# Second attention period: row maxima of the first and seventh head pairs placed earlier, last k projection moved to the values' bank, last v projection whole in one place

## What was changed

At the end of the first period the last sequence's k is projected into bank VAL instead of M_BANKS[1]; the first attention output goes through W_o with all its products of the high part first, waiting for the low part only then (until now used in the last period only); and both tiles of the last v are projected there, where one of them used to follow in the second period. In its place there the second period has four matmuls without use. ScalarE copies that v after the second head instead of the fourth. The first `max_pair` of the second period goes ahead of the matmuls without use and of h2's transposes, in the same step of the loop, and VectorE's `h2T_whole(0)` follows the first two row maxima. The seventh `max_pair` (n = 12) goes right behind the sixth, ahead of the third group of values. ScalarE's load of the Gelu table, in every period but the first, goes ahead of `copy_o(i, 1)` instead of behind it.

```diff
 # ScalarE, in the period's loop over heads and behind it
-                    if i == 1 and n == 3:
+                    if i == 1 and n == 1:
                         copy_v(B - 1, ACC)
+                if i >= 1:
+                    table(ACT.Gelu_apprx_tanh)
                 copy_o(i, 1)
                 c = i - 1
                 if i == 0:
                     copy_negmax(1)
                     oT_high(0)
                     q_high(B - 1, ACC)
-                    k_high(B - 1, M_BANKS[1])
+                    k_high(B - 1, VAL)
                 else:
-                    table(ACT.Gelu_apprx_tanh)
                     if i + 1 < B:
                         copy_negmax(i + 1)
...
 # VectorE
-                if i == 1:
-                    h2T_whole(0)
                 for n in range(NH):
                     if i + 1 < B:
                         row_max(i + 1, n)
-                    if i >= 2 and n == 1:
+                    if i >= 1 and n == 1:
                         h2T_whole(i - 1)
...
-                    k_low(B - 1, M_BANKS[1])
+                    k_low(B - 1, VAL)
...
 # TensorE: max_pair, project_o, h2_transpose
-                if n == 0 and b == 2:
-                    pe.wait_ge(k_lo, B)
...
             def project_o(i):
                 pe.wait_ge(oT_hi, i + 1)
                 pe.wait_ge(oT_lo, i + 1)
-                if i == 0:
-                    pe.wait_ge(w_lo, 1)
...
-            def project_o_last():
-
-                i = B - 1
+            def project_o_high_first(i):
+
                 pe.wait_ge(oT_hi, i + 1)
+                if i == 0:
+                    pe.wait_ge(w_lo, 1)
                 for t in range(TT):
                     for k in range(KT):
                         for w in range(2):
...
             def h2_transpose(a):
                 pe.wait_ge(h2_ready, a + 1)
+                if a == 0:
+                    pe.wait_ge(k_lo, B)
...
 # TensorE, the loop over pairs
+                    if i == 1 and n == 4:
+                        max_pair(i + 1, 0)
                     if i == 1 and n in (2, 4):
                         keep_busy(M_BANKS[2], 6)
                     if i == 1 and n == 4:
                         h2_transpose(a)
-                    if i == 1 and n == 6:
                         pe.wait_ge(v_ready, B)
                         keep_busy(ACC, 8)
-                    if i < 2 and n >= LAG:
+                    if i == 0 and n >= LAG:
                         max_pair(i + 1, n - LAG)
+                    if i == 1 and n >= 6:
+                        max_pair(i + 1, n - 4)
+                    if i == 1 and n == NH - 2:
+                        max_pair(i + 1, NH - 4)
...
                     if i == 1 and n == 0:
-                        project_v(B - 1, ACC, (1,))
+                        keep_busy(M_BANKS[2], 4)
...
-                if i < 2:
+                if i == 0:
                     max_pair(i + 1, NH - LAG)
                 values(i, SET - 1, 0)
                 values(i, SET - 1, 1)
                 if i < 2:
                     max_pair(i + 1, NH - LAG + 2)
...
                     o_back(0)
-                    project_k(B - 1, M_BANKS[1])
-                    project_o(0)
+                    project_k(B - 1, VAL)
+                    project_o_high_first(0)
                     pe.wait_ge(q_lo, B)
-                    project_v(B - 1, ACC, (0,))
+                    project_v(B - 1, ACC)
                     continue
...
                 else:
-                    project_o_last()
+                    project_o_high_first(i)
                     mlp_in(a, 3, 1)
```

## What the kernel has to compute

```python
# adapter, with weights made for each sequence
down = relu(einsum('bld,bnd->bln', x, Wd + dWd) + bd)
x = x + einsum('bln,bdn->bld', down, Wu + dWu) + bu
# block: 16 heads of 16, softmax attention, then an MLP 256 -> 1024 -> 256
h = layernorm(x) * g1 + b1
q, k, v = split(h @ W_qkv.T + b_qkv)
attn = softmax(q @ k.T / sqrt(16))
x = x + ((attn @ v) @ W_o.T + b_o) * a1
h = layernorm(x) * g2 + b2
x = x + (gelu(h @ W_f1.T + b_f1) @ W_f2.T + b_f2) * a2
```

## The kernel as it stood

| | |
|---|---|
| median of 3 runs | 324.48 us (324.34 to 324.57) |
| profiled execution, its own time | 324.58 us |
| its span in the profile | 322.8 us |
| TensorE busy | 300.2 us, 93% |
| VectorE busy | 205.2 us, 64% |
| ScalarE busy | 204.0 us, 63% |
| GpSimd busy | 109.5 us, 34% |
| chain that ended last | PE 79%, DMA 11%, DVE 3%, ACT 3%, issue 2% |
| the second period's stretch, 128.30 to 154.90 us | 26.60 us, TensorE busy 26.58 us, granted clock 1.00 |
| the third period's, 154.90 to 180.26 us | 25.36 us, TensorE busy 25.32 us, granted clock 1.00 |

### Its profile

One profiled execution on the slowest core, in us unless ns is written; L12 is line 12 of the kernel. 1 busy time (PEld: TensorE's weight loads), 2 busy tenths in 40 slices (PEclk: granted clock), 3 DMA queues, 4 the chain that ended last, 5 costly groups with the idle time before them and its releaser, 6 DMA issues.

```text
span 322.8 us, 6672 instructions
## 1 busy us (share of the span) xinstructions
PE 300.2 (93%) x2644; PEld 236.1 (73%) x2644; DVE 205.2 (64%) x420; ACT 204.0 (63%) x410; POOL 109.5 (34%) x100
## 2 busy tenths in 40 slices
PE   0599789999999899999999999999999999999995
PEld 0132228978889668769779878978978968978995
DVE  0022217766998876786985986885795796631852
ACT  0322104567676883769769778877876966986570
POOL 5000625565353460670251232233143134053220
PEclk9979999999999999999999999999999999999999
DMA  7999999958965325423025025014204302001010
GB/s 282 422 423 421 419 398 399 412 220 280 362 246 197 133 84 177 201 81 119 2 71 193 0 67 175 26 57 134 75 18 151 97 2 67 2 3 66 2 35 33
DMA packets 17743, 52.89 MB, mean 164 GB/s; under 512 B 2080, under 2 KB 4768, under 8 KB 14256
## 3 DMA queue, kind: packets, MB, share of 16 engines
q1 hardware_dynamic: 17712, 52.46, 44.5%
HBM read 41.82 MB, written 10.50 MB: 162 GB/s over the span
## 4 chain that ended last, share of the span: by engine, by line
PE 79%; DMA 11%; DVE 3%; ACT 3%; issue 2%; SPq 1%; POOL 1%; DVEq 0%; POOLq 0%; ACTq 0%
PE PS L1015 41%; PE PS L1231 9%; PE PS L1211 7%; DMA ring<-wdelta_in 6%; PE PS L1180 6%; PE PS L1379 3%; DMA wqkv_f<-wqkv_in 3%; PE PS L1048 3%; PE PS L1270 2%; DMA base<-base_in 2%; PE PS L1041 1%; PE PS L1030 1%; PE PS L1195 1%; DVE negmax L833 1%; PE PS L1189 1%
## 5 line engine op out<-in xcount | busy, mean ns | idle before, releaser
L833 DVE TENSOR_REDUCE negmax<-PS 128x2 f32<-128x512 f32 x128 | 81.9, 686 | 13.1 <-PE PS L1180 12.5
L690 ACT ACTIVATE probs<-PS 128x512 f32<-128x512 f32 x128 | 68.6, 601 | 28.0 <-PE PS L1211 27.9
L398 POOL TENSOR_TENSOR rs<-ve,neghalf 128x2 f32<-128x2 f32 x16 | 13.8, 863 | 89.5 <-DVE ve L758 87.7
L1015 PE MATMUL PS<-wf_hi,g_hi 128*128 128x256 f32 x128 | 38.2, 299 | 0.3 <-DVE g_lo L744 0.3
L1015 PE MATMUL PS<-h2T_hi,wf_hi 128*128 128x256 f32 x124 | 37.7, 304 | 0.0
L1379 PE MATMUL PS<-ring,hbd 128*32 128x512 f32 x128 | 26.5, 698 | 11.1 <-DMA base<-base_in 10.2
L1015 PE MATMUL PS<-wf_lo,g_hi 128*128 128x256 f32 x128 | 36.2, 283 | 0.0
L1015 PE MATMUL PS<-wf_hi,g_lo 128*128 128x256 f32 x128 | 36.1, 282 | 0.0
L1015 PE MATMUL PS<-h2T_lo,wf_hi 128*128 128x256 f32 x124 | 35.0, 282 | 0.0
L1015 PE MATMUL PS<-h2T_hi,wf_lo 128*128 128x256 f32 x124 | 35.0, 282 | 0.0
L1231 PE MATMUL PS<-probs,v_all 128*32 128x256 f32 x512 | 33.0, 384 | 0.0
(11 more groups left out here) (148 smaller groups left out, 677.0 us busy)
## 6 DMA issues: line engine op xcount, KB each, us to landing
ring<-wdelta_in SPq DMA_DIRECT2D x15, 1024.0 KB, 17.5
qk_scr<-qk_parts SPq DMA_DIRECT2D x7, 1024.0 KB, 6.2
q_stack<-qk_scr SPq DMA_DIRECT2D x24, 256.0 KB, 3.2
k_stack<-qk_scr SPq DMA_DIRECT2D x24, 256.0 KB, 3.5
wf_f<-wf_in SPq DMA_DIRECT2D x2, 1024.0 KB, 12.9
a<-a_scr SPq DMA_DIRECT2D x8, 256.0 KB, 3.3
out<-X SPq DMA_DIRECT2D x7, 256.0 KB, 2.6
ring<-wdelta_in SPq DMA_DIRECT2D x2, 512.0 KB, 20.0
```

The source lines that it names most:

```text
L398: pool.tensor_tensor(rs[:, :], ve[:, :], neghalf[:, :], ALU.pow).then_inc(rs_ready, 1)
L690: act.activation(probs[s % 2][:, j].rearrange("p t q -> p (t q)"), bank(s_bank(i, n)), ACT.Exp, scale=DH ** -0.5).then_inc(exp_done, 1)
L833: dve.tensor_reduce(negmax[:, :, r * NE * G + e * G + g], bank2(banks[n % len(banks)] if banks else max_bank(b, n)), AX.X, ALU.max, negate ...
L1015: m = pe.matmul(out_, lhs[a], rhs[c], start=first and i == 0 and a == c == 0, stop=last and i == n - 1 and a == 1, **kw)
```

## Expected

The prediction took TensorE to bound the kernel where the change acts, busy for all but 0.02 us of the second period. It summed 0.1 + 0.75 + 0.1 = +0.9 us to 325.4 us, range 324.5 to 326.0.

## On the chip

Run time stayed within half a per cent, up by 0.25%.

The changed kernel takes 325.37 us (median of 20 runs, 325.22 to 326.27) against 324.51 us for the kernel before on the same chip (20 runs, 324.31 to 325.61). The ratio is 1.0025, with a 95% interval of 1.002 to 1.0031: slower by 0.86 us, within the range that was forecast. The profiled execution took 325.49 us, its span is 323.7 us (before 322.8), TensorE is busy for 301.2 us, VectorE for 205.2, ScalarE for 204.3.

What follows compares the result with a forecast made beforehand.

Steps and rivals of the forecast that it cites:

- the reworked border of the first and second period: Up to the second period's sixth max pair: gains and losses roughly cancel, 0 to +0.2 us, entered in the sum as 0.1.
- the seventh max pair of the second period: Main term: the pair writes a bank of the sixth that VectorE must read first; TensorE waits about 0.8 us, +0.75 us.
- the table load: ScalarE's Gelu table load first may hold up the o transposes by 0.0 to 0.1 us in each of five periods: +0.1 us.
- The prediction's way to a faster kernel: h2 0.45 us sooner, earlier first pair gives VectorE a lead, seventh pair's wait shrinks: 324.0 us; faster given 0.10.
- That the load gains nothing by coming first: Before ScalarE's copy of the attention outputs: loading the table first gives nothing, as ScalarE waited there anyway, 1.28 us idle.
- four matmuls without use, 0.5 us: Second period, TensorE: the added matmuls cost about 0.5 us at the pace of the others, cancelling the 0.45 us gain.
- the idle 0.45 us: End of the first period: TensorE's standstill until oT's low part is there goes with the high products first, 0.45 us.
- the 0.3 us that four matmuls save against half of v's projection: Second period: this saving is lost because ScalarE's 0.67 us copy of v precedes the third exponential, which the third score pair awaits.

## Looking back

### Why the total was right, and two of its three terms were not

The prediction was +0.9 us in three terms: 0 to +0.2 us for the reworked border of the first and second period, +0.75 us for the seventh max pair of the second period, and +0.1 us for the table load. Measured was +0.86 us. The traces before and after differ by -0.39 us from the first period's last copy of the attention outputs to the sixth max pair of the second period, by +0.70 us from there to the third period, and by +0.64 us over the five periods that follow. That the total was met is luck: the first term was too high by 0.49 us, the last too low by 0.54, and the two errors cancelled.

**The main cause is two new delays of like size.** They cost 1.34 us together, of which the rest of the change gave 0.39 back. One delay is the seventh max pair, which now stands ahead of the values. With it alone put back behind them, the part of the trace that it sits in took 13.62 us instead of 14.33, as in the kernel before (13.63). The other is the Gelu table load ahead of the second copy of the attention outputs. With it alone moved in the kernel before, the kernel was slower by 0.15% (interval 0.06% to 0.23%), and five periods took 127.46 us instead of 126.85. With both undone, the rest of the change made the kernel faster: 324.35 against 324.93 us, ratio 0.999 (0.998 to 0.9999). Beside the same 324.93 us, with only the seventh pair ahead of the values it took 325.16 us, and with only the table load ahead of the copy 324.94.

**The seventh pair: right in mechanism and size.** The prediction said that the pair writes a bank of the sixth, that VectorE must read that first, and that the values which used to cover this are now behind the wait, about 0.8 us. In the profile after, this is what stands between the pairs in the chain that ended last:

```profile
141.27 0.02 issue
141.29 0.70 DVE negmax L834
142.00 0.04 issue
142.04 0.50 PE PS L1177 x4
142.54 1.86 PE PS L1228 x32
```

TensorE's wait was 0.79 us. The two groups of values in one run took 1.86 us instead of twice 1.00, which gives a little back, so that 0.70 us is left. The prediction's way to a faster kernel was that an earlier first pair would give VectorE a lead and shrink the wait. It failed because VectorE could have no lead here: the maximum that is waited for is of the pair just made. VectorE was itself idle for 0.28 us until TensorE had made that pair:

```profile
141.29 2.58 DVE L834 TENSOR_REDUCE negmax<-PS 128x2 f32<-128x512 f32 x4 [0.28 <-PE PS L1177]
```

**The table load: the term was mis-sized, 0.64 us instead of 0.1.** The prediction saw that ScalarE was idle for 1.28 us ahead of the copy, and that the load needs 1.28 us with a dummy, a one-element activation, of 0.20 us behind it. It put the overrun at 0.0 to 0.1 us for each of five periods, and the sum at the low end; even the high end, 0.5 us, falls short. The overrun was 0.13 us in each of the five, with no slack behind it. This can be read before the change, from the timelines of ScalarE and of the weight loads:

```profile
169.96 0.60 ACT L585 ACTIVATE o_aug<-PS 128x512 f32<-128x512 f32 x1 [1.28 <-PE PS L1231]
```

```profile
170.40 0.19 PEld L1015 LDWEIGHTS PS<-h2T_hi,wf_lo 128*128 128x128 f32 x1
170.61 0.86 PEld L1270 LDWEIGHTS PS<-ident,o_aug 128*128 128x128 f32 x8
```

The copy ended at 170.56 and the weight loads of the transposes that read it began at 170.61. They came 0.21 us behind the load before them; in the second period, where the copy was done 0.43 us before (144.77), they came 0.13 us behind (145.07 and 145.20). So TensorE had been waiting for the copy a little already, and whatever delays the copy delays the transposes. After the change the copy and the weight loads are:

```profile
170.39 0.58 ACT L585 ACTIVATE o_aug<-PS 128x512 f32<-128x512 f32 x1
```

```profile
171.02 0.86 PEld L1267 LDWEIGHTS PS<-ident,o_aug 128*128 128x128 f32 x8
```

The copy ends at 170.97 and the load follows 0.05 us later. The profile names no wait here: the modelled ends of the matmuls cover it, and the chain shows it as eight transposes of 1.03 us instead of 0.90. Five times 0.13 us is the 0.64 us. The last period does not have it: there load and dummy ended before the values did (294.83 against 294.85 us), and the transposes take 0.90 us in both kernels. Nor has the second: the dummy began at 143.45 us and the copy at 144.47, so load and dummy were hidden; they were hidden too with the table load moved alone (143.68 and 143.97). That the load gains nothing by coming first was right: ScalarE's next work, the copy of the negated maxima, started 0.05 us behind the end of TensorE's transposes of them before (171.97 against 171.92 us), and starts 0.04 us behind it still (172.37 against 172.33), after 1.40 us of idle time.

The Trainium skill, page ScalarE: Activation LUTs, section What ACT_TABLE_LOAD costs, states 1283 ns for the load and about 1380 ns of drain, together about 2.66 us for a switch of tables. The trace agrees on the load (1.28 us) and shows no such drain here: from the end of the exponentials to the start of the copy it was 1.42 us with load and dummy between them. By the page's sum, as an estimate (2.66 less the 1.28 us that ScalarE was idle), each of the five periods would have lost about 1.4 us. They lost 0.13.

**The border of the two periods: wrong sign, -0.39 us instead of 0 to +0.2.** The prediction set four matmuls without use, 0.5 us, against the idle 0.45 us that the high part first would take away, and held that the 0.3 us that four matmuls save against half of v's projection were lost to ScalarE's earlier copy of v. Three things were otherwise.

- The four matmuls cost next to nothing. Without them the second score pair started 1.19 us behind the first, with them 1.20, since it waits for the first exponential either way.
- At the border TensorE ran 24 matmuls without a gap in 2.89 us (125.28 to 128.17). Before, 18 took 2.99 us (125.31 to 128.30), with the 0.45 us of idle time and a wait for VectorE's product of the attention output at the end, 0.16 us, which the prediction left out.
- The early copy of v does hold up the third score pair, but for 0.21 us and not 0.3: with the copy late again the stretch to the sixth max pair was 12.54 us against 12.75. In the kernel before it was 12.97 us. In the chain of the changed kernel the copy stands between the exponentials ahead of the third score pair:

```profile
128.65 1.09 ACT probs L690 x2
129.73 0.56 ACT v_all L564 x2
130.29 0.50 ACT probs L690
130.78 0.04 issue
130.83 0.51 PE PS L1208 x4
```

By place, 0.17 us of the 0.39 are gained up to the second period's first score pair (8.28 us before from the start of the copy, 120.02 to 128.30; 8.11 after, 119.99 to 128.10) and 0.22 behind it. How the 0.39 us divides over k's other bank, the order of the output projection and the place of v's projection is not shown: these were not run one by one.

### What to carry to other kernels

Before filling an engine's idle time with work, find when its next result is needed. An idle time of 1.28 us ahead of a copy is no room for a load of 1.28 us and its dummy if the copy's reader starts 0.05 us after it, and a few hundredths or tenths of a microsecond in every period add up to as much as one visible wait. A matmul group that needs a bank which its predecessor has just filled should have other work between them, as the values were here. And a total that comes out as forecast confirms none of its terms: the parts have to be compared one by one, best as intervals within one trace.

### What was not expected of the hardware

A stall of TensorE in which the transposes waited 0.13 us for ScalarE shows neither as idle time nor as a wait: TensorE is busy for 25.32 of the third period's 25.36 us before, and for 25.46 of its 25.50 us after. Only the weight loads' timeline and the length that the chain gives to the piece (1.03 against 0.90 us) tell of it. And the kernel without the four matmuls without use, which differs from the changed one in the second period only, had everything from the front stage's load of W_qkv on 0.63 to 0.65 us later in its profile (the load started at 45.20 instead of 44.57 us), and seven of its 12 times were 326.13 us or more, against one of the changed kernel's 20; the cause is open.
